# Storing the first two experts' lists early and gathering half of the first expert's rows ahead of its block

### What is the reference?

```python
xt = x.reshape(n, h)                          # 4096 x 256
S = jax.nn.sigmoid(xt @ Wg).T                 # 8 x 4096
G, I = jax.lax.top_k(S, k)                    # k = 1024
ex = xt[I]
hid = jax.nn.gelu(jnp.einsum('ekh,ehf->ekf', ex, W1) + b1[:, None, :], approximate=False)
out = (jnp.einsum('ekf,efh->ekh', hid, W2) + b2[:, None, :]) * G[..., None]
new_x = jnp.zeros_like(xt).at[I.reshape(-1)].add(out.reshape(-1, h))
```

### Which lines change?

The lists, their copies, the gathered rows and their semaphores move out of the expert block into an object that both blocks use. The list sums lie in four PSUM tiles, one for each block of two experts, and TensorE signals after each expert. VectorE turns the sums of a block into token numbers after the next block's one-hots. The first block's two lists are stored and loaded back by themselves, and GpSimd copies the first list and issues four of its gathers in the choice block. The store of the other six is issued at that block's end and waited for in the expert block, behind the issue of the second expert's weights, where those lists are then loaded. The other four gathers of the first expert stand first in GpSimd's part of the expert block.

```diff
@@ -1186,7 +1186,32 @@
         engine.tensor_tensor(lo, stage, hi.bitcast(F32), ALU.subtract).then_inc(ready, 1)
 
 
-def choose_phase(nc, ident, gate_all, row_stored, lists_dram, const, weights, w1_dram, w2_dram):
+class ExpertInput:
+
+
+    def __init__(self, s):
+        self.lists = s.sb("lists", [P, EXPERTS, TOPK // P], I32)
+        self.lst = [s.sb(f"lst{i}", [P, TOPK // P], I32) for i in range(2)]
+        self.xg = [s.sb(f"xg{i}", [P, TOPK // P, ROW]) for i in range(2)]
+        self.first_loaded = s.sem("first_loaded")
+        self.list_stored = s.sem("list_stored")
+        self.lst_ready = s.sem("lst_ready")
+        self.waited = s.sem("waited")
+        self.gathered = [[s.sem(f"gathered{i}{part}") for part in range(2)] for i in range(2)]
+
+    def take_list(self, pool, e, par):
+        pool.tensor_copy(self.lst[par][:], self.lists[:, ds(e, 1), :].rearrange("p o s -> p (o s)")).then_inc(self.lst_ready, 1)
+        pool.wait_ge(self.lst_ready, e + 1)
+        pool.sem_inc(self.waited, 1)
+
+    def gather(self, pool, table_dram, par, part):
+        for t in range(part * TOPK // P // 2, (part + 1) * TOPK // P // 2):
+            pool.indirect_dma_start(out=self.xg[par][:, t, :], out_offset=None, in_=table_dram,
+                                    in_offset=bass.IndirectOffsetOnAxis(ap=self.lst[par][:, t:t + 1], axis=0)
+                                    ).then_inc(self.gathered[par][part], 16)
+
+
+def choose_phase(nc, ident, gate_all, row_stored, lists_dram, table_dram, const, weights, inputs, w1_dram, w2_dram):
 
 
 
@@ -1242,7 +1267,7 @@
         gate_ps = s.ps("gate", [P, J])
         count_ps = s.ps("count", [P, 4])
         turn_ps = s.ps("turn", [P, 2 * M])
-        list_ps = s.ps("list", [HI, EXPERTS, 2 * LO])
+        list_ps = [s.ps(f"list{i}", [HI, 2, 2 * LO]) for i in range(EXPERTS // 2)]
 
         gate_turned = s.sem("gate_turned")
         started = s.sem("started")
@@ -1262,7 +1287,9 @@
         tile_ready = s.sem("tile_ready")
         list_ready = s.sem("list_ready")
         token_ready = s.sem("token_ready")
-        list_stored = s.sem("list_stored")
+        tiles_ready = s.sem("tiles_ready")
+        first_stored = s.sem("first_stored")
+        list_stored = inputs.list_stored
         BLOCK = 2 * CH
         BLOCKS = EXPERTS // 2
 
@@ -1281,8 +1308,11 @@
                 for r in row_stored:
                     sp.wait_ge(r, 32 * (NT // 2))
                 sp.wait_ge(token_ready, 1)
-                sp.dma_start(lists_dram.rearrange("e (h l) -> h e l", l=LO), token[:]).then_inc(list_stored, 16)
-                sp.wait_ge(list_stored, 16)
+                sp.dma_start(lists_dram[0:2].rearrange("e (h l) -> h e l", l=LO), token[:, 0:2, :]).then_inc(first_stored, 16)
+                sp.wait_ge(first_stored, 16)
+                sp.dma_start(inputs.lists[:, 0:2, :], lists_dram[0:2].rearrange("e (p s) -> p e s", s=TOPK // P)).then_inc(inputs.first_loaded, 16)
+                sp.wait_ge(token_ready, BLOCKS)
+                sp.dma_start(lists_dram[2:EXPERTS].rearrange("e (h l) -> h e l", l=LO), token[:, 2:EXPERTS, :]).then_inc(list_stored, 16)
 
             @block.tensor
             def _(pe):
@@ -1314,9 +1344,9 @@
                     for par in range(2):
                         for c in range(CH):
                             col = par * P + e * CH + c
-                            last = pe.matmul(list_ps[:, e, :], hi_hot[:, col, :], lo_val[:, col, :, :],
+                            last = pe.matmul(list_ps[e // 2][:, e % 2, :], hi_hot[:, col, :], lo_val[:, col, :, :],
                                              start=(par == 0 and c == 0), stop=(par == 1 and c == CH - 1))
-                last.then_inc(list_ready, 1)
+                    last.then_inc(list_ready, 1)
 
             @block.gpsimd
             def _(pool):
@@ -1330,6 +1360,9 @@
                 pool.memset(ones[:], 1.0).then_inc(started, 1)
                 for number in range(2 * weights.PIECES):
                     weights.rest(pool, 0, 0, number)
+                pool.wait_ge(inputs.first_loaded, 16)
+                inputs.take_list(pool, 0, 0)
+                inputs.gather(pool, table_dram, 0, 0)
 
             @block.scalar
             def _(act):
@@ -1400,6 +1433,14 @@
                 dve.tensor_copy(turned[:].rearrange("p h m two -> p (h m) two"),
                                 turn_ps[:].unsqueeze(2).broadcast_to([P, 2 * M, 2])).then_inc(turned_ready, 1)
                 dve.wait_ge(turned_ready, 1)
+
+                def tokens(b):
+                    dve.wait_ge(list_ready, 2 * (b + 1))
+                    dve.tensor_copy(tiles[:HI, 2 * b:2 * b + 2, :, :].rearrange("p e a l -> p e (a l)"), list_ps[b][:]).then_inc(tiles_ready, 1)
+                    dve.wait_ge(tiles_ready, b + 1)
+                    dve.scalar_tensor_tensor(token[:, 2 * b:2 * b + 2, :], tiles[:HI, 2 * b:2 * b + 2, 1, :], float(P),
+                                             tiles[:HI, 2 * b:2 * b + 2, 0, :], ALU.mult, ALU.add).then_inc(token_ready, 1)
+
                 for b in range(BLOCKS):
                     for hot, n, ready in ((lo_hot, 1, lo_ready), (hi_hot, 0, hi_ready)):
                         for r in range(2):
@@ -1407,15 +1448,14 @@
                                                      iota_bf[:].rearrange("p (l two) -> p l two", two=2).unsqueeze(1).broadcast_to([P, BLOCK, LO // 2, 2]),
                                                      ALU.is_equal)
                         last.then_inc(ready, 1)
+                    if b > 0:
+                        tokens(b - 1)
                     dve.wait_ge(lo_ready, b + 1)
                     for r in range(2):
                         last = dve.tensor_tensor(block_of(lo_val[:, :, 1, :], b, r), block_of(lo_hot, b, r),
                                                  over_pairs(tile_bf[:].rearrange("p r e c two -> p (r e c) two"), b, r), ALU.mult)
                     last.then_inc(tile_ready, 1)
-                dve.wait_ge(list_ready, 1)
-                dve.tensor_copy(tiles[:HI].rearrange("p e a l -> p e (a l)"), list_ps[:]).then_inc(stepped, 1)
-                dve.wait_ge(stepped, 2 * ROUNDS + 2)
-                dve.scalar_tensor_tensor(token[:], tiles[:HI, :, 1, :], float(P), tiles[:HI, :, 0, :], ALU.mult, ALU.add).then_inc(token_ready, 1)
+                tokens(BLOCKS - 1)
 
 
 class Half:
@@ -1432,7 +1472,7 @@
         return Half(self.pair, self.number + n)
 
 
-def expert_phase(nc, ident, weights, lists_dram, table_dram, acc_dram, w1_dram, b1_dram, w2_dram, b2_dram):
+def expert_phase(nc, ident, weights, inputs, lists_dram, table_dram, acc_dram, w1_dram, b1_dram, w2_dram, b2_dram):
 
 
 
@@ -1450,13 +1490,11 @@
     RING_H = 4
     with ExitStack() as ctx:
         s = Scope(nc, ctx, "expert")
-        lists = s.sb("lists", [P, EXPERTS, ST], I32)
-        lst = [s.sb(f"lst{i}", [P, ST], I32) for i in range(2)]
+        lists, lst, xg, gathered = inputs.lists, inputs.lst, inputs.xg, inputs.gathered
         w1_hi, w1_lo, w2_hi, w2_lo = weights.w1_hi, weights.w1_lo, weights.w2_hi, weights.w2_lo
         w1_ready, w2_ready = weights.w1_ready, weights.w2_ready
         b1 = [s.sb(f"b1{i}", [P, FT]) for i in range(2)]
         b2 = [s.sb(f"b2{i}", [P, D]) for i in range(2)]
-        xg = [s.sb(f"xg{i}", [P, ST, ROW]) for i in range(2)]
         gate = [s.sb(f"gate{i}", [P, ST]) for i in range(2)]
         x_hi = [s.sb(f"x_hi{i}", [P, KH, W], F32R) for i in range(2)]
         x_lo = [s.sb(f"x_lo{i}", [P, KH, W], F32R) for i in range(2)]
@@ -1472,9 +1510,7 @@
         lists_loaded = s.sem("lists_loaded")
         b1_loaded = [s.sem(f"b1_loaded{i}") for i in range(2)]
         b2_loaded = [s.sem(f"b2_loaded{i}") for i in range(2)]
-        gathered = [[s.sem(f"gathered{i}{part}") for part in range(2)] for i in range(2)]
         scattered = [s.sem(f"scattered{i}") for i in range(2)]
-        lst_ready = s.sem("lst_ready")
         gate_ready = s.sem("gate_ready")
         turned = s.sem("turned")
         x_high = s.sem("x_high")
@@ -1486,7 +1522,7 @@
         hid_used = s.sem("hid_used")
         biased = s.sem("biased")
         rows_ready = s.sem("rows_ready")
-        waited = s.sem("waited")
+        waited = inputs.waited
         PAIRS = EXPERTS // 2
 
         def halves(eng, half):
@@ -1508,7 +1544,6 @@
 
             @block.sync
             def _(sp):
-                sp.dma_start(lists[:], lists_dram.rearrange("e (p s) -> p e s", s=ST)).then_inc(lists_loaded, 16)
 
                 def load(pair, par, first=False):
                     e = 2 * pair + par
@@ -1526,6 +1561,8 @@
 
                 load(0, 0, first=True)
                 load(0, 1, first=True)
+                sp.wait_ge(inputs.list_stored, 16)
+                sp.dma_start(lists[:, 2:EXPERTS, :], lists_dram[2:EXPERTS].rearrange("e (p s) -> p e s", s=ST)).then_inc(lists_loaded, 16)
                 with sp.Fori(1, PAIRS) as i:
                     load(i, 0)
```

(19 more changed lines are left out.)

### What does the profiler show before the change?

The page is one execution under the profiler, slowest core; times in us unless marked ns, Lnnn a source line. Parts: engine busy times, 40 slices in busy tenths (PEclk is TensorE's granted clock), DMA queues, the critical chain, the costliest instruction groups (busy, mean ns, idle before and its releaser), DMA issues. The chain is left out here.

```text
span 1388.3 us, 25930 instructions
## 1 busy us (share of the span) xinstructions
PE 1079.9 (78%) x8527; PEld 733.4 (53%) x8527; DVE 1000.8 (72%) x1898; ACT 751.8 (54%) x1601; POOL 794.1 (57%) x730
## 2 busy tenths in 40 slices
PE   5877778787777766888888888213999999999980
PEld 1332323233232224666666666103899989999970
DVE  2999999999999984787787776574455555555534
ACT  4666575666657624666667665202555555555433
POOL 2686776768677654777777775403144644454423
PEclk8999999999999997999999998556999999999995
DMA  3000000000000001111111100203134444434227
GB/s 108 16 16 1 16 0 15 1 15 15 0 1 0 1 0 33 37 35 42 38 34 43 38 31 33 77 0 110 55 66 108 97 104 72 107 84 79 42 22 254
DMA packets 43463, 64.01 MB, mean 46 GB/s; under 512 B 8288, under 2 KB 34592, under 8 KB 41248
## 3 DMA queue, kind: packets, MB, share of 16 engines
q1 hardware_dynamic: 31104, 46.11, 10.0%
q0 software_dynamic: 12288, 17.05, 7.5%
HBM read 42.00 MB, written 21.14 MB: 45 GB/s over the span
## 5 line engine op out<-in xcount | busy, mean ns | idle before, releaser
L514 POOL TENSOR_TENSOR scan_hc<-scan_state,scan_c_sb 128x1024 f32<-128x1024 f32 x128 | 305.4, 2391 | 142.8 <-DVE scan_state L442 132.9
L442 DVE TENSOR_TENSOR_SCAN scan_state<-scan_decay,scan_drive_ps 128x512 f32<-128x512 f32 x256 | 297.7, 1205 | 0.2
L223 PE MATMUL scan_y_ps<-scan_hc,all_ident 128*128 128x512 f32 x520 | 256.6, 617 | 3.1 <-POOL scan_hc L514 3.1
L1662 DVE TENSOR_TENSOR expert_hid_lo<-expert_hid,expert_hid_hi 128x512 fp32r<-128x512 f32 x128 | 88.6, 692 | 176.6 <-ACT expert_hid_hi L1646 163.4
L1559 POOL DMA_INDIRECT acc<-expert_rows,expert_lst x64 | 113.0, 1766 | 179.5 <-DVE expert_rows L1688 163.1
L1641 ACT ACTIVATE expert_hid<-expert_h_ps,expert_b 128x512 f32<-128x512 f32 x128 | 88.3, 690 | 199.0 <-PE expert_h_ps L556 175.8
L326 ACT ACTIVATE scan_decay<-scan_delta,scan_a_neg 128x508 f32<-128x508 f32 x256 | 169.6, 716 | 7.4 <-POOL scan_delta L496 7.2
L435 DVE TENSOR_TENSOR scan_drive_ps<-scan_dx,scan_b_ps 128x512 f32<-128x512 f32 x256 | 162.6, 681 | 14.3 <-POOL scan_dx L501 10.3
L368 ACT ACTIVATE scan_c_sb<-scan_c_ps 128x512 f32<-128x512 f32 x128 | 76.6, 599 | 138.7 <-PE scan_c_ps L216 129.6
L556 PE MATMUL expert_o_ps<-weights_w_hi,expert_hid_lo 128*128 128x256 f32 x512 | 143.2, 280 | 0.0
L223 PEld LDWEIGHTS scan_y_ps<-scan_hc,all_ident 128*128 128x128 f32 x520 | 99.8, 197 | 82.0 <-issue 72.7
(11 more groups left out here) (221 smaller groups left out, 2452.9 us busy)
## 6 DMA issues: line engine op xcount, KB each, us to landing
weights_w<-w SPq DMA_DIRECT2D x16, 1024.0 KB
table<-all_row SPq DMA_DIRECT2D x32, 132.0 KB, 1.8
scan_xT<-xT SPq DMA_DIRECT2D x8, 512.0 KB, 4.0
attn_ctxT<-ctxT SPq DMA_DIRECT2D x32, 128.0 KB, 2.4
acc<-all_row SPq DMA_DIRECT2D x32, 128.0 KB, 1.7
final_a<-acc SPq DMA_DIRECT2D x8, 512.0 KB, 6.5
out<-final_o SPq DMA_DIRECT2D x8, 512.0 KB, 4.2
expert_b<-b SPq DMA_DIRECT2D x8, 128.0 KB, 3.0
```

Source lines behind the costliest of these rows:

```text
L223: last = pe.matmul(y_ps[k][:], ident[0][:], hc[:, n % RING, k, :], start=False, stop=(n == NS - 1))
L442: dve.tensor_tensor_scan(state[:, n % RING, k, :], decay[:, n % RING, k, :, :].rearrange("p b t -> p (b t)"), drive_ps[k][:], 0.0, ALU.mul ...
L514: pool.tensor_tensor(hc[:, n % RING, :, :], state[:, n % RING, :, :], c_sb[:, n % RING, :].unsqueeze(1).broadcast_to([P, KH, GT]), ALU.mul ...
L1662: dve.tensor_tensor(hid_lo[:, f % RING_H, :], hid[:, f % 2, :], hid_hi[:, f % RING_H, :].bitcast(F32), ALU.subtract).then_inc(hid_ready, 1)
```

### What were the times without the change?

| what | value |
|---|---|
| median of the runs | 1385.7 us |
| the profiled execution | 1390.1 us, its span 1388.3 us |
| TensorE, busy share of the span | 78% |
| VectorE, busy share of the span | 72% |
| GpSimd, busy share of the span | 57% |
| 935 to 951 us: TensorE busy, granted clock | 9.48 us, 0.82 |
| 951 to 967 us: TensorE busy, granted clock | 0.32 us, 0.61 |
| 951 to 967 us: the DMA engines' share, rate | 0.64, 208 GB/s |
| 975 to 985 us: TensorE busy, granted clock | 10.00 us, 1.00 |
| 985 to 1040 us: TensorE busy, granted clock | 55.00 us, 1.00 |

### Faster or slower?

The kernel needs nearly the same time, 0.3% less.

The changed kernel takes 1381.82 us (median of 12 runs, 1379.55 to 1384.62) against 1385.64 us before (12 runs, 1383.73 to 1388.96). The ratio is 0.997, with a 95% interval of 0.9961 to 0.9979, so the gain is between 2.9 and 5.4 us; 9.7 us had been forecast. The profiled execution of the changed kernel took 1379.55 us and spans 1377.7 us, 10.6 us less than that of before. Times with a plus sign are therefore counted from the start of that cast; so counted, a time of one trace can be held against that of another.

A forecast was written before the change was run, and what follows sets the result against it. From the last list matmul to the expert block's first transpose, a chain of waits, no full engine, was taken to set the time. First hidden tile 975.2 - 965.5 = 9.7 us earlier, so 1385.7 - 9.7 = 1376.0 us, range 1372.0 to 1380.0.

The forecast's parts named there:

- a gain of 11.8 us was forecast for the transposes: Expert block's start: the first transposes can start as the block begins, near 954.8 us, 11.8 us earlier.
- the forecast had 1.0 us: Expert block's start: it begins near 954.8 us instead of 953.76, as the last store's landing is no longer waited for.
- the added token steps: Choice block: three token steps of 0.5 us each beside the stall delay the lists by some 2.8 us in all.
- one wait of 1.2 us: Choice block: VectorE stalls about 1.2 us, as the first block's sums are done at 941.09 us against 939.86.
- 2.2 us were forecast: Choice block's end: the last store is issued near 954 us rather than 951.82.
- its way to the other side: VectorE's one-hots hold up GpSimd's early gathers and the block's end waits, or weights and gathers land late: 1388.5 us.
- the prediction took 6.2 us: Choice block: from GpSimd's list copy to the fourth gather's end takes 6.2 us as before; early gathers end near 952.
- the first hidden tile 10.7 us after the block's start: Expert block: VectorE needs the gates before its first hidden tile, expected near 965.5 us instead of 975.20.
- the weights and the gathers would travel together: Expert block: second expert's weights are issued 1 us later, and the first expert's last four gathers travel with them.
- TensorE at full clock once it works again: Expert block after the first transposes: TensorE is busy at full clock; no size of its own given.
- TensorE would pass the gain on to the end without a gap: Expert block after the first transposes: TensorE is busy without a gap, so a gain there should reach the end.

### Why the prediction missed: right way, too large a gain

The forecast was 1376.0 us, within 1372.0 to 1380.0 us, for a gain of 9.7 us. Measured were 1381.82 us against 1385.64 us, a gain of 3.8 us, 2.9 to 5.4 us by the interval. In the two traces, counted from the last step that both kernels do alike (the cast that writes the turned slots), the expert block's last matmul starts 415.3 us later before the change and 409.9 us later after it: 5.4 us. All sums below are of this 5.4 us; the 1.6 us between it and the medians lie within the interval and were not traced further. A token step is VectorE's turning of one block's sums into token numbers; a hidden tile is a piece of the first matmul's result, split for the second.

**The main cause of the gain: half of the first expert's rows is in SBUF when the expert block begins.** The first transposes come at 24.4 us from that cast instead of 34.1 us. With the lists early but all gathers left in the expert block the kernel took 1388.93 us against 1385.83 us before, ratio 1.0018 (1.0002 to 1.0035): slower. So the early gathers bring all of it, and the early lists are only their means. This step had the right mechanism: a gain of 11.8 us was forecast for the transposes, and they got 9.7 us.

**The main cause of the shortfall, and the term that was mis-sized most: the expert block begins 3.1 us later than before, and the forecast had 1.0 us.** The prediction put this delay down to the added token steps. It counted 0.5 us for a step and one wait of 1.2 us. The steps measure 0.28 and 0.21 us, as thought, and the first wait 1.35 us. Missing was that the wait comes back: TensorE ran the second block of sums at a granted clock of 0.50 as well (3.57 us against 2.03 us at full clock before), so VectorE waited 1.35 us again, and the last store slipped by 4.1 us where 2.2 us were forecast. Which blocks are slow differs from trace to trace, but in all five traces with the steps in this place the last store left 23.1 to 23.4 us after the cast. The token steps alone, put into the kernel before, cost 3.5 us at the last matmul and gave 1390.08 us, ratio 1.0026 (1.001 to 1.0043).

**The same delay has a second cause, which the prediction had only as its way to the other side: GpSimd at the block's end.** From the copy of the list to the end of the fourth gather the prediction took 6.2 us, as before the change; it was 9.5 us, because one early gather took 3.79 us instead of 0.95 us beside VectorE's one-hot work. And the block begins 2.25 us after the last gather ends, which was not in the sum. When the token steps were moved so that VectorE did not wait between blocks, the last store left 3.8 us earlier and the block still began at 23.9 us, not 24.3 us, from the cast; with two early gathers instead of four as well it began at 21.3 us, as before the change (21.2 us). With the steps where the change has them and no early gather it began at 24.1 us. So either cause alone delays the block nearly as much as both together. In the changed kernel the two limits lie close together: the last store's issue ends at 951.05 us, and without early gathers the block began 0.39 us after that point, which would be 951.44 us; GpSimd's last early gather ends at 949.48 us, and with the 2.25 us of the other runs that gives 951.73 us. The block begins at 951.72 us.

**The wait that costs most in the changed kernel: VectorE fetches the gates of the whole expert ahead of its first hidden tile, and that fetch waits for the other four gathers.** The prediction had this wait in its sum: it put the first hidden tile 10.7 us after the block's start, without saying how it came to that, and the tile came 12.3 us after it. VectorE stood 8.30 us at the fetch, TensorE then 3.21 us without a hidden tile, and the granted clock, which had risen to full, fell to 0.50 again for 3.40 us. With the fetch moved a few column blocks back, the kernel took 1376.33 us, ratio 0.992 (0.9896 to 0.9944); by the traces the last matmul came 4.3 us earlier than in the changed kernel, 2.8 us by the hidden tile and 1.5 us by the second fall of the clock, which was gone. That is the price of the wait, not the size of the miss. It equals the 4.3 us by which the traces fall short of the forecast (9.7 less 5.4 us) only by chance, as the forecast had most of the wait in it. The mis-sized part is 1.6 us, and the fall of the clock was not foreseen.

**Why those gathers are late: the second expert's weights.** The prediction said that the weights and the gathers would travel together, and allowed too little for it. The last gather ended on GpSimd at 957.11 us and the fetch could start only at 963.94 us, 6.8 us later, with the DMA engines 94 to 100% busy. With the weights held until the gathers had landed it was 2.2 us. But ScalarE needs those weights in the same stretch: it then waited 5.27 us for them, and the last matmul came 1.5 us later than in the changed kernel (411.4 against 409.9 us). The Trainium skill's page "DMA: Bandwidth & Descriptors", section "Queues, rings and completion order", says that each DMA engine goes round-robin over the queues with work, a packet from each at a time; the two runs agree with that in direction, 2.2 us alone and 6.8 us beside the weights.

**The sum as it stands.** Of the forecast 9.7 us, 2.1 us went to the later start of the block (3.1 us instead of 1.0 us) and 1.6 us to the later landing of the gathers (12.3 us instead of 10.7 us), which leaves the 6.0 us by which the first hidden tile came earlier. From there to the last matmul another 0.6 us is lost: the stretch from the first second-layer product to the last matmul grew by 1.4 us (372.4 against 371.0 us) with the second fall of the clock, less 0.8 us since TensorE took up the first tile at once. The prediction also had TensorE at full clock once it works again. It was at 0.50 for the first 3.98 us of products before the change and for the first 3.15 us after it, so that this was wrong but about the same on both sides. The forecast that TensorE would pass the gain on to the end without a gap failed in the 3.21 us before the first second-layer product, and held after it.

### What carries over to other kernels?

When inputs are brought ahead, look for the next wait on the same transfer and ask whether its reader needs the data yet: here a fetch of gates used a half later held the pipeline, and moving it gave 4.3 us on top of the change's own 5.4 us. A step put into a pipeline between the producer of one block and the next can cost a wait at every block: here one wait of 1.2 us was foreseen and two of 1.35 us came, the second while TensorE's granted clock was at 0.50. Count a block's end from every engine, not only from the one that finished last before: here the next block began 2.25 us after GpSimd's last gather.

### What did the runs show of the hardware?

In each of the five traces with early gathers, one of them took far longer than the usual 0.95 us: 3.79, 4.08, 4.08, 4.44 and 4.09 us. It ended 0.9 to 1.15 us after VectorE's unbroken run of one-hot and product operations did: at 946.61 us in the changed kernel, where the run broke off at 945.67 us, and at 945.56 us after 944.41 us with the token steps behind the products. The operations are TENSOR_TENSOR with both inputs in SBUF. The Trainium skill's page "SBUF — State Buffer", section "Who interferes with whom", says that a VectorE instruction with two SBUF inputs contends with a GpSimd instruction that reads SBUF. The traces agree with that, 4.08 us against 0.95 us, as an indirect gather has a list in SBUF to read; that this reading is what was held up was not tried.

Between the end of GpSimd's last early gather and the next block stood 2.24 to 2.28 us in all five traces with early gathers, whether the last store had left 0.7 us or 4.0 us before the block began. It is near the 2.2 us that four gathers took to land with the weights held, but whether it is their landing or a fixed cost at the block's end for GpSimd was not tried. With no gather in the choice block the next block began 0.39 us after the issue of the last store ended (952.13 to 952.52 us).

The clock in the choice block was not the same from trace to trace: of the four blocks of sums, the first was slow in all eight traces (3.25 to 3.57 us, granted clock 0.50 to 0.58); the second took 3.57 us (0.50) in the changed kernel and 2.03 us (1.00) in the one with the gate fetch moved, whose third and fourth took 2.83 us (0.67) and 3.38 us (0.55), although both do the same work there. What decides this was not found.
